# An early normalization, early fetches and early scatters before a message passing stage

### Which function is being tuned?

```
h = maximum(layernorm(x), 0)              # x: 3125 nodes x 32, f32
# message passing (L0), 50,000 edges + 3125 self edges in the kernel's 53,125
msgs = relu(concat(h[dst], h[src], ef) @ W1m + b1m) @ W2m + b2m
agg  = segment_sum(msgs, dst)
x    = x + mlp2(concat(h, agg))
# then three attention layers, one equivariant layer, and two graph
# convolutions of two hops each, each behind its own layernorm and relu
```

### Which lines change?

`x` is loaded first and normalized at the head of *graph*, where ScalarE also stores the two node tables; then GpSimd fetches the sources of three chunks (1, 2 and 3) into a buffer of their own. *graph* gets four buffers for the destination runs instead of two, and their loads wait for the store of the table. The scatters of node rows run on GpSimd in *links*. The stages mp_norm and mp_publish are gone from this place. In *mp_edges* 16 chunks are fetched instead of 19, with five buffers instead of three; 7 are picked as before; the transposes, copies and stores of the sums come one turn later, and the loads of the next starts no longer stand behind the store of sums. The diff is cut.

```diff
+PRE = 3
+PERIOD_MP = 4
+LAST_PICKED = 24
+gathered_mp = [c for c in range(C) if c % PERIOD_MP or c > LAST_PICKED]
+
+
+def gather_rows(pool, m, to, c, sem):
+
+    for r in range(R):
+        pool.indirect_dma_start(to[:, r, :], None, m.table, bass.IndirectOffsetOnAxis(ap=m.src[:, c * T + r:c * T + r + 1], axis=0))\
+            .then_inc(sem, 16)
...
+            sp.dma_start(m.x[:, :], a.x.rearrange("(p b) f -> p (b f)", b=BN)).then_inc(s["x_loaded"], 16)
...
+            sp.wait_ge(s["table_stored"], 16)
             for g in range(G):
-                after(sp, s["keep_made"], g - 1)
                 for q in range(Q):
                     r = g * Q + q
-                    sp.dma_start(run[g % 2][32 * q:32 * q + 32, :], a.dst_ext[r * RW:r * RW + RW + 1].partition_broadcast(32))\
-                      .then_inc(s[f"run_loaded{g % 2}"], 16)
+                    sp.dma_start(run[g][32 * q:32 * q + 32, :], a.dst_ext[r * RW:r * RW + RW + 1].partition_broadcast(32))\
+                      .then_inc(s[f"run_loaded{g}"], 16)
...
+            pool.wait_ge(s["src_loaded"], 16)
+            pool.wait_ge(s["table_stored"], 16)
+            for x in range(PRE):
+                gather_rows(pool, m, m.pre[:, x, :, :], gathered_mp[x], s["pre_rows"])
+            pool.wait_ge(s["pre_rows"], 16 * R * PRE)
+
+        @block.scalar
+        def _(act):
+            act.wait_ge(s["var_ready"], 1)
+            act.activation(var[:, :], var[:, :], ACT.Sqrt).then_inc(s["std_ready"], 1)
+            act.wait_ge(s["h_made"], 1)
+            act.dma_start(m.table.rearrange("(p b) f -> p (b f)", b=BN), m.h[:, :]).then_inc(s["table_stored"], 16)
+            act.wait_ge(s["h_stored"], 1)
+            act.dma_start(m.wide.rearrange("(p b) f -> p (b f)", b=BN), m.h_self[0:PN, :, :].rearrange("p b f -> p (b f)"))\
+               .then_inc(s["wide_stored"], 16)
+            act.wait_ge(s["wide_stored"], 16)
...
+            step(dve.memset(m.h_self[:, :, :], 0.0))
+            x3, n3, o3 = (v[:, :].rearrange("p (b f) -> p b f", f=D) for v in (m.x, normed, m.h))
+            dve.wait_ge(s["x_loaded"], 16)
+            step(dve.tensor_reduce(mean[:, :], x3, AX.X, ALU.add))
+            step(dve.tensor_scalar(mean[:, :], mean[:, :], 1.0 / D, None, ALU.mult))
+            step(dve.tensor_tensor(o3, x3, mean[:, :].unsqueeze(2).broadcast_to([PN, BN, D]), ALU.subtract))
+            step(dve.tensor_tensor(n3, o3, o3, ALU.mult))
+            step(dve.tensor_reduce(var[:, :], n3, AX.X, ALU.add))
+            dve.tensor_scalar(var[:, :], var[:, :], 1.0 / D, EPS, ALU.mult, ALU.add).then_inc(s["var_ready"], 1)
+            dve.wait_ge(s["std_ready"], 1)
+            step(dve.reciprocal(var[:, :], var[:, :]))
+            step(dve.tensor_tensor(n3, o3, var[:, :].unsqueeze(2).broadcast_to([PN, BN, D]), ALU.mult))
+            dve.tensor_scalar(m.h[:, :], normed[:, :], 0.0, None, ALU.max).then_inc(s["h_made"], 1)
+            dve.wait_ge(s["h_made"], 1)
+            dve.tensor_copy(m.h_self[0:PN, :, 0:D], o3).then_inc(s["h_stored"], 1)
...
+                dve.wait_ge(s[f"run_loaded{g}"], 16 * Q)
+                dve.tensor_tensor(m.keep[:, g, :], run[g][:, 1:RW + 1], run[g][:, 0:RW], ALU.is_equal)
...
+            for b in range(BN):
+                pool.indirect_dma_start(m.starts, bass.IndirectOffsetOnAxis(ap=m.first[:, b:b + 1], axis=0),
+                                        m.h_self[:, b, :], None).then_inc(s["rows_scattered"], 16)
+                if b == BN - 3:
+                    pool.indirect_dma_start(border[:, :], None, m.wide, bass.IndirectOffsetOnAxis(ap=m.range_dst[:, 0:1], axis=0))\
+                        .then_inc(s["border_rows"], 16)
...
+            sp.wait_ge(s["rows_scattered"], 16 * BN)
+            sp.wait_ge(s["border_rows"], 16)
+            sp.dma_start(m.starts[0:R, :], border[:, :]).then_inc(s["border_stored"], 16)
...
+    DEEP, DEEP_SRC = 3, 5
+    gathered = gathered_mp
+    PICKS = Q * len(range(0, LAST_PICKED + 1, PERIOD))
...
+        rows = [sb(f"rows{k}", [128, R, D]) for k in range(DEEP_SRC)]
...
-            load(1)
-            load(2)
+            for c in range(1, DEEP):
+                load_starts(c)
+                load_ef(c)
             for n in range(2, LEAD + 4):
                 load_links(n)
-            for c in range(C):
-                sp.wait_ge(s["sums_copied"], c + 1)
-                sp.dma_start(m.sums_chunks[c], ob[c % 2][:, :]).then_inc(s[f"sums_stored{c % 2}"], 16)
-                if c + DEEP < C:
-                    load(c + DEEP)
-                if c + LEAD + 4 < PICKS:
-                    load_links(c + LEAD + 4)
+            for t in range(C + 2):
+                if t + DEEP < C:
+                    load_starts(t + DEEP)
+                    load_ef(t + DEEP)
+                if t + LEAD + 4 < PICKS:
+                    load_links(t + LEAD + 4)
+                if t >= 2:
+                    c = t - 2
+                    sp.wait_ge(s["sums_copied"], c + 1)
+                    sp.dma_start(m.sums_chunks[c], ob[c % 2][:, :]).then_inc(s[f"sums_stored{c % 2}"], 16)
...
+            for x, c in enumerate(gathered[PRE:]):
+                if x >= DEEP_SRC:
+                    pool.wait_ge(s["src_turned"], gathered[PRE + x - DEEP_SRC] + 1)
+                gather_rows(pool, m, rows[x % DEEP_SRC], c, s[f"src_rows{x % DEEP_SRC}"])
...
+                if 0 <= t - 3 < C:
+                    c = t - 3
                     act.wait_ge(s["sums_turned"], c + 1)
...
-                if c % PERIOD == 0:
+                if c not in gathered:
...
+                    x = gathered.index(c) - PRE
+                    held = m.pre[:, PRE + x, :, :] if x < 0 else rows[x % DEEP_SRC]
+                    if x >= 0:
+                        pe.wait_ge(s[f"src_rows{x % DEEP_SRC}"], 16 * T * (x // DEEP_SRC + 1))
...
+                if 0 <= t - 3 < C:
+                    sums(t - 3)
...
-        graph_step(nc, m)
-        links_step(nc, m)
-        norm_step(nc, m, "mp_norm")
-        publish_step(nc, m, "mp_publish")
-        mp_edges_step(nc, m)
+        with Step(nc, "early") as st:
+            m.pre = st.sb("rows", [128, PRE, R, D])
+            graph_step(nc, m)
+            links_step(nc, m)
+            mp_edges_step(nc, m)
```

More of the change, by code:

```diff
@@ L141, in graph_step @@
         sb = st.sb
[L142 to L145, removed]
+        s = st.sems("consts_made", "dst_loaded", "small_loaded", *[f"run_loaded{g}" for g in range(G)], "prep",
+                 "onehots_made", "counted", "tot_ready", "base_ready", "zero_made", "zero_stored",
+                 "src_loaded", "crosses_made", "crosses_turned", "crosses_copied", "chain", "x_loaded", "var_ready", "std_ready", "h_made", "h_stored", "table_stored", "wide_stored", "pre_rows")
+        normed = sb("normed", [PN, BN * D])
+        mean, var = sb("mean", [PN, BN]), sb("var", [PN, BN])
+        run = [sb(f"dst_run{k}", [128, RW + 1], I32) for k in range(G)]
         dst = sb("dst_ids", [128, C * T], I32)
@@ L180, in _ @@
             sp.dma_start(m.ew[:, :], a.ew_t).then_inc(s["small_loaded"], 16)
-            sp.dma_start(m.x[:, :], a.x.rearrange("(p b) f -> p (b f)", b=BN)).then_inc(s["small_loaded"], 16)
             sp.dma_start(m.range_dst[:, :], a.dst_ext[1:1 + EP].rearrange("(r e) -> r e", r=R)[:, 0:1],
                          allow_slow_non_contiguous=True).then_inc(s["small_loaded"], 16)
+            sp.wait_ge(s["table_stored"], 16)
             for g in range(G):
-                after(sp, s["keep_made"], g - 1)
                 for q in range(Q):
                     r = g * Q + q
-                    sp.dma_start(run[g % 2][32 * q:32 * q + 32, :], a.dst_ext[r * RW:r * RW + RW + 1].partition_broadcast(32))\
-                      .then_inc(s[f"run_loaded{g % 2}"], 16)
+                    sp.dma_start(run[g][32 * q:32 * q + 32, :], a.dst_ext[r * RW:r * RW + RW + 1].partition_broadcast(32))\
+                      .then_inc(s[f"run_loaded{g}"], 16)
             sp.wait_ge(s["zero_made"], 1)
@@ L196, in _ @@
             sp.wait_ge(s["zero_stored"], 16 * ZD)
-            sp.wait_ge(s["small_loaded"], 48)
+            sp.wait_ge(s["small_loaded"], 32)
             sp.wait_ge(s["src_loaded"], 16)
@@ L226, in _ @@
             dve.sem_inc(s["onehots_made"], CREDIT)
-            dve.memset(m.h_self[:, :, :], 0.0)
+            step(dve.memset(m.h_self[:, :, :], 0.0))
[13 more added lines that the diff above has]
+            dve.tensor_copy(m.h_self[0:PN, :, 0:D], o3).then_inc(s["h_stored"], 1)
             dve.wait_ge(s["dst_loaded"], 16)
@@ L261, in _ @@
             for g in range(G):
-                dve.wait_ge(s[f"run_loaded{g % 2}"], 16 * Q * (g // 2 + 1))
-                dve.tensor_tensor(m.keep[:, g, :], run[g % 2][:, 1:RW + 1], run[g % 2][:, 0:RW],
-                                  ALU.is_equal).then_inc(s["keep_made"], 1)
+                dve.wait_ge(s[f"run_loaded{g}"], 16 * Q)
```

(43 more changed lines are left out.)

### What does the profiler show before the change?

How to read it: one execution, slowest core, us unless ns; L and a number is a source line. 1 busy time by engine, 2 the same in 40 slices (tenths; PEclk the granted TensorE clock), 3 DMA queues, 4 the chain that set the end, 5 groups by cost and what they waited for, 6 DMA issues and landing times. The chain is left out here.

```text
span 5443.6 us, 76397 instructions
## 1 busy us (share of the span) xinstructions
PE 4185.9 (77%) x28496; PEld 2007.0 (37%) x28496; DVE 2873.9 (53%) x5736; ACT 1309.2 (24%) x2338; POOL 2972.5 (55%) x3001
## 2 busy tenths in 40 slices
PE   4477538868877877967886956999959789598795
PEld 3132214432254432353442342333324334344343
DVE  7343145556534556634546636888845355255353
ACT  0021103346513345613345611121200000000000
POOL 0677227752237752237761237766347667476674
PEclk9999569989968988968998957999979899699797
DMA  4243124422214421214431212222123234143341
GB/s 127 55 81 74 21 41 75 71 47 71 65 30 70 73 51 58 71 30 66 73 62 51 73 24 49 48 49 45 34 52 96 66 95 99 42 97 79 74 101 39
DMA packets 686215, 343.48 MB, mean 63 GB/s; under 512 B 517349, under 2 KB 609612, under 8 KB 684316
## 3 DMA queue, kind: packets, MB, share of 16 engines
q1 hardware_dynamic: 592854, 289.64, 21.5%
q0 software_dynamic: 90208, 47.12, 7.2%
q10 hardware_dynamic: 2790, 1.91, 0.1%
HBM read 225.28 MB, written 105.43 MB: 61 GB/s over the span
## 5 line engine op out<-in xcount | busy, mean ns | idle before, releaser
L2678 PE MATMUL tag_hop_ps_p<-tag_hop_mask,tag_pick_table 125*128 125x512 bf16 x4368 | 985.3, 382 | 153.7 <-DVE tag_hop_mask L2617 153.7
L2594 POOL DMA_INDIRECT tag_hop_rows<-node_table,src_ids x832 | 857.3, 1030 | 361.2 <-issue 261.8
L1185 POOL DMA_INDIRECT gat_scores_rows<-node_table,src_ids x912 | 867.9, 952 | 297.9 <-issue 276.7
L2678 PEld LDWEIGHTS tag_hop_ps_p<-tag_hop_mask,tag_pick_table 125*128 125x128 bf16 x4368 | 425.3, 98 | 675.7 <-issue 209.4
L1856 POOL TENSOR_TENSOR gat_messages_weighted<-gat_messages_wide,gat_messages_y 128x512 f32<-128x512 f32 x156 | 198.2, 1271 | 719.2 <-ACT gat_messages_wide L1813 719.2
L2201 POOL DMA_INDIRECT equi_edges_rows<-node_table,src_ids x416 | 410.5, 987 | 181.6 <-issue 123.3
L1202 ACT ACTIVATE gat_scores_bent<-gat_scores_ps_u,gat_bsum 128x512 f32<-128x512 f32 x624 | 378.0, 688 | 423.9 <-PE gat_scores_ps_u L1287 423.9
L1760 DVE TENSOR_TENSOR gat_messages_weighted<-gat_messages_ps_a,gat_messages_y 128x512 f32<-128x512 f32 x468 | 310.4, 684 | 256.8 <-PE gat_messages_ps_a L1699 249.6
L2399 DVE TENSOR_TENSOR equi_edges_prod<-equi_edges_ps_g,equi_edges_hidden 128x1024 f32<-128x1024 f32 x312 | 366.0, 1215 | 113.5 <-PE equi_edges_ps_g L2315 110.0
L1274 PE MATMUL gat_scores_ps_p<-gat_scores_mask,gat_scores_table 125*128 125x512 bf16 x1512 | 356.4, 384 | 0.0
L2724 ACT ACTIVATE tag_hop_ob<-tag_hop_ps_s 128x512 f32<-128x512 f32 x104 | 62.1, 597 | 1221.2 <-PE tag_hop_ps_s L2703 1218.8
(11 more groups left out here) (529 smaller groups left out, 6389.1 us busy)
## 6 DMA issues: line engine op xcount, KB each, us to landing
tag_hop_plc<-place_natural SPq DMA_DIRECT2D x52, 512.0 KB
sums_dram<-tag_hop_ob SPq DMA_DIRECT2D x104, 256.0 KB
tag_hop_grp<-group_natural SPq DMA_DIRECT2D x52, 500.0 KB
gat_sums<-gat_messages_ob SPq DMA_DIRECT2D x78, 320.0 KB
gat_scores_starts<-starts_dram SPq DMA_DIRECT2D x78, 256.0 KB
gat_values<-gat_scores_xs SPq DMA_DIRECT2D x78, 256.0 KB
gat_messages_values<-gat_values SPq DMA_DIRECT2D x78, 256.0 KB
gat_scores_rows<-node_table,src_ids POOLq DMA_INDIRECT x912
```

What stands on the lines that cost most here:

```text
L1185: pool.indirect_dma_start(rows[x % DEEP][:, r, :], None, m.table, bass.IndirectOffsetOnAxis(ap=m.src[:, c * T + r:c * T + r + 1], axis=0))\
L2594: pool.indirect_dma_start(rows[i % 2][:, r, :], None, m.table, bass.IndirectOffsetOnAxis(ap=m.src[:, 2 * i * T + r:2 * i * T + r + 1], axi ...
L2678: last = pe.matmul(ps_p[:, q, :], table[:, v, b * 128:(b + 1) * 128], mask[b][:, q, :], start=(b == 0 and v == 0), stop=(b == G1 - 1 and v ...
```

### How fast was the old version?

| | us |
|---|---|
| median of 3 runs | 5440.54 |
| the profiled execution: its own time | 5445.35 |
| its span | 5443.6 |
| the four keep rows of graph (3.6 each), first start to last end | 77.20 to 102.60 |
| first VectorE row of links | 121.44 |
| VectorE rows of mp_norm, first start to last end | 135.24 to 141.98 |
| store of the node table in mp_publish | 142.87 |
| first GpSimd row of mp_edges | 181.20 |
| ScalarE's first copy of sources, end of its wait | 231.1 |
| last GpSimd fetch of mp_edges, start | 565.32 |
| last copy of sums in mp_edges, end | 605.50 |
| first GpSimd row of mp_collect | 609.25 |
| matmuls of mp_edges from 225 on, sum of the rows of its lines | 305.5 |
| granted TensorE clock, mean of the span | 0.867 of full speed |

### Faster or slower?

The edit saved 1.5% of the run time.

| | before | after |
|---|---|---|
| median us (runs) | 5441.19 (4) | 5358.74 (4), 5352.76 to 5361.84 |
| ratio to before, 95% interval | 1 | 0.9848 [0.9831, 0.9865] |
| span of the profiled execution | 5443.6 | 5360.1 |
| links opens (first VectorE row) | 121.44 | 131.65 |
| mp_edges opens (first GpSimd row) | 181.20 | 169.35 |

At the opening of mp_collect the new kernel is 87.3 us ahead: 11.85 us of it were there when mp_edges opened, 75.46 us came inside mp_edges. The spans differ by 83.5 us; from mp_collect on the two take 4835.0 and 4838.8 us.

The account below looks back on a forecast made before the run. GpSimd's indirect transfers were taken to bind before the change, TensorE in message passing after it. Message passing opening near 151 and collecting near 523 instead of 608.6 meant 85 us less: 5,357 us predicted, between 5,332 and 5,386.

Parts of the forecast that it names:

- The head: Graph and links, before message passing: links opens at about 114 and message passing at about 151, 30 us gained.
- The 48 early fetches: GpSimd's 48 early gathers ahead of message passing take 61 us and fit behind the one-hots.
- The first turn of the loop: Message passing: TensorE's first turn stays 50 us after the stage opens, as weights and links load first; near 201.
- 256 fetches take 323 us: Message passing: GpSimd issues 256 gathers instead of 304, 323 us instead of 384, done near 476.
- Then GpSimd ceases to bind, and TensorE does: Message passing: with GpSimd done near 476, TensorE sets the pace; the stage ends near 519, collecting begins near 523.
- TensorE's matmuls take 305 us, and some 12 us of tail are left: Message passing from turn 0 near 201: 305 us of matmuls and some 12 us of tail, ending near 519.
- The waits for scan, rows and starts mostly go: TensorE's waits for second scan (47.3 us), source rows (29.7) and starts (14.7) mostly go, by later sums, held chunks, earlier loads.
- Denser matmuls lose the clock: Message passing rival: half clock for half the stage makes 305 us 458, ending near 660, about 5,490 us; slower given 0.03.
- a third of the waits kept: Message passing: if turns keep a third of their waits, the gain is 60 us instead of 85.

### Why was the prediction right, and where its steps missed?

The time forecast was 5,357 us and 5358.74 was measured; mp_collect was put at 523 and opened at 521.3. The main cause of the gain is the path of GpSimd's indirect transfers, one per 1.27 us: the message passing stage issues 256 instead of 304 of them and the scatters begin earlier. Of the 87.3 us gained when mp_collect opens, 70.5 us are the earlier start of the last fetch (494.9 against 565.3); the other 16.8 us are what TensorE has left behind that fetch (26.4 us against 43.3). By groups of changes, read at the opening of mp_collect (608.6 before, 521.3 after):

| what was in the kernel | mp_collect opens | gain |
|---|---|---|
| the kernel before | 608.6 | |
| normalization first, scatters in links; message passing as before | 580.3 | 28.3 |
| also five buffers, later sums, earlier loads | 563.7 | 16.6 |
| also two chunks held | 526.1 | 37.6 |
| also the third chunk | 521.3 | 4.8 |

Point by point:

- *The head (graph and links, with normalization and scatters in them) gains 30 us; links opens near 114, message passing near 151.* Right for what the head does alone, without early fetches: 114.8 and 152.7, and 28.3 us. The links stage did become as long as its scatters, and VectorE's wait before it went from 6.56 to 0.91 us. That this had been a wait for the zero stores is likely: before the change the DMA engines were still busy at a share of 0.72 from 115 to 121, and no run moved these stores alone.
- *The 48 early fetches take 61 us and fit behind the one-hots.* This step failed. They took 104.5 us, from 20.7 to 125.2, as a fetch takes 2.33 us beside the one-hot rows (VectorE's comparisons for the edge count) and 3.23 us beside the keep rows (its comparisons of neighbouring destinations) instead of 0.94. Links opened at 131.65 and message passing at 169.35, 18 us later than forecast. With the one-hots held back until the fetches were through, each took 0.95 us.
- *The first turn of the loop (turn 0) comes 50 us after the stage opens.* Right: 49.5 us.
- *256 fetches take 323 us.* Right: 171.0 to 494.9, 1.27 us apart. *Then GpSimd ceases to bind, and TensorE does* was wrong for the end of the stage: with the stage open 18 us later, the last fetch came at 494.9 and not at 476, and TensorE still waited 20.1 us for rows, in four turns behind 400. Without any held chunk it waited 64.5 us.
- *TensorE's matmuls take 305 us, and some 12 us of tail are left.* Mis-sized. The 305 was a sum over lines from 225 on: 6.0 us of it lie before turn 0, and some 17 us are matmuls that overlap and count twice. The windows show 282.1 us busy before (231 to 606) and 264.2 us after (219 to 518) for the same 1450 matmuls, at granted clocks of 0.98 and 0.84 before, of 1.00 and 0.88 after. From turn 0 to the opening of mp_collect the forecast had 322 us, and it took 302.4: 264.2 us of matmuls and 38.2 us without, so the matmuls were put 41 us too high and the rest 21 us too low.
- *The waits for scan, rows and starts mostly go.* Right for two of the three: 47.3 to 1.4 for the scan, 14.7 to 0 for starts, but 29.7 to 20.1 for rows. But a wait that goes is not a gain of its size: with the sums put back in their old turn 47.7 us of waits returned and mp_collect opened only 13.2 us later.
- *Denser matmuls lose the clock* was the way to the other side. It did not happen; the clock rose a little.
- The sums are off by some us in places: 523 instead of 608.6 gives 5,355 us and not 5,357; a third of the waits kept (91.7 us in all) is 31 us and leaves a gain of 54 and not 60; a stage that ends near 660 gives about 5,496 and not 5,490.

So the total came out right by luck, as two errors of some 20 us cancelled: the stage opened 18 us late, and the part from turn 0 on was forecast 20 us too long. From mp_collect on the kernel took 3.8 us more, within the 14 us over which that part varies between kernels with the same code there.

On the slow fetches the Trainium skill bears, in "SBUF — State Buffer", Who interferes with whom: VectorE and GpSimd share a pair of SBUF ports, and a VectorE instruction with two SBUF inputs contends with a GpSimd instruction that reads SBUF. The trace agrees as far as it goes: the one-hot and keep rows are tensor_tensor with both inputs in SBUF, an indirect fetch reads its indices from SBUF, and beside them it takes 2.33 and 3.23 us instead of 0.94. The same section infers that making descriptors is not held up by tensor_tensor; the whole fetch, which reads its indices and makes descriptors, is held up here, and no run tells which of its two parts waits. That it is the port was not tested by itself: the runs show that VectorE's rows do it and that DMA traffic does not.

### What carries over to other kernels?

Work moved under an idle engine is not free because the engine is idle: price it beside what its neighbours do there. Here an indirect DMA beside two-input VectorE rows cost 2.5 to 3.4 times its usual time, and the third chunk held was paid back almost whole (4.8 us gained for 16 fetches fewer in the stage). Work fetched ahead also needs buffers behind it, since with three instead of five the engine that had got ahead stood still for 34 us. To size what an engine needs, take its busy time in windows, not the sum of its lines; and do not add up waits that hide each other.

### What did the runs show that was not expected?

GpSimd's indirect DMA falls in step with VectorE's instructions: 2.64 us from start to start beside pairs of one-hot rows (2.24 and 0.57 us, which overlap a little), 3.54 us beside keep rows of 3.6 us, so about one DMA for each keep row or each pair of one-hot rows. VectorE did not pay: a one-hot row took 2.24 us with and without fetches beside it, and four keep rows 14.23 us. In message passing, beside mask rows (tensor_scalar) and scans, 256 fetches took 0.965 us each on the mean. Most of them took 0.94 us. The four longest took 1.58 to 1.98 us, and each began within half a microsecond behind the start of mask rows (such as the fetch at 283.42 behind the mask rows at 283.37); so mask rows can hold a fetch up as well, though they have one large input.
